# Decayed neighbour aggregation: another order of steps, other transfer sizes, and small moves between engines

### What does this kernel compute?

```python
support = input @ weight
mask = (adj != 0).astype(support.dtype)
rank = jnp.cumsum(mask, axis=1)
deg = rank[:, -1:]
k = jnp.minimum(deg, 100.0)
pos = rank - (deg - k)
w = mask * jnp.where(pos > 0, 0.5 ** (k - pos), 0.0)
out = w @ support + bias
result = layernorm(x + out)      # over 64 columns, no scale, no shift
```

### Which lines change?

The order of the chunks after step 16 is now 0 and two of the other three, in turn, so that chunk 0 comes every third step (before, from step 48 to 97, after two and three steps in turn). Transfers are of 4 steps until step 88, then 16 of 2 steps and 12 of 1 step (before: 4 steps until step 116, then 4 and 8). The residuals stand at steps 12, 20, 28 and 36 (before 40, 52, 64 and 76). The first `weigh` stands ahead of two copies of the support, chunk 2 is copied by ScalarE, the warm-up has 12 matmuls for 14, and the reciprocal root of chunks 2 and 3 is the sum of two terms, which leaves out one step of the sequence behind ScalarE's Sqrt.

```diff
@@ -15,12 +15,15 @@
             steps.append((left[c], c))
             left[c] -= 1
 
-    for n in range(12):
+    for n in range(4):
         take(0, 1, 2, 3)
-    for n in range(10):
-        take(0, 1, 0, 2, 3)
+    other = 0
     while left[0] >= 0:
-        take(0, 1, 2, 3)
+        take(0, 1 + other % 3, 1 + (other + 1) % 3)
+        other += 2
+    while other % 3:
+        take(1 + other % 3)
+        other += 1
     while left[1] >= 0:
         take(1, 2, 3)
     assert left == [-1] * 4
@@ -29,7 +32,7 @@
 
 def _pieces(steps):
 
-    sizes = [2, 2] + [4] * ((steps - 4 - 20) // 4) + [2] * 4 + [1] * 8
+    sizes = [2, 2] + [4] * ((steps - 4 - 48) // 4) + [2] * 16 + [1] * 12
     firsts = [4 + sum(sizes[:n]) for n in range(len(sizes))]
     assert firsts[-1] + 1 == steps
     return list(zip(firsts, sizes))
@@ -71,9 +74,9 @@
     WRING = 8
     LAG = 2
     H = C // 2
-    WARM = 14
-    SINGLES = STEPS - 8
-    COPY0, TURN0, SQUARE0 = 104, 108, 111
+    WARM = 12
+    SINGLES = STEPS - 12
+    COPY0, TURN0, SQUARE0 = 106, 110, 113
     sched = _schedule(NB)
     pieces = _pieces(STEPS)
     final = [max(s for s in range(STEPS) if sched[s][1] == c) for c in range(CH)]
@@ -82,8 +85,8 @@
         if b < NB - 1:
             before[s] = max(e for e in range(s) if sched[e][1] == c)
             after[before[s]] = s
-    assert final == [98, 129, 130, 131]
-    RES0, RES_STEP = 40, 12
+    assert final == [100, 129, 130, 131]
+    RES0, RES_STEP = 12, 8
     LSB = 128
     TAG = 2 ** 14
     SELF = TAG - LSB
@@ -234,7 +236,7 @@
                              base=0, pattern=[[-1, 2 * D]], channel_multiplier=1).then_inc(centre_done, 1)
             gp.memset(ident[:], 0.0).then_inc(ident_done, 1)
             gp.memset(mhalf[:], -0.5).then_inc(mhalf_done, 1)
-            gp.memset(eps[:], EPS / 4).then_inc(mhalf_done, 1)
+            gp.memset(eps[:], 4 * EPS).then_inc(mhalf_done, 1)
             pool.wait_ge(ident_done, 1)
             gp.affine_select(out=ident[:], in_=ident[:], compare_op=ALU.not_equal, fill=1.0, base=0,
                              pattern=[[-1, P]], channel_multiplier=1).then_inc(ident_done, 1)
@@ -310,10 +312,10 @@
                 last.then_inc(multiplied, 1)
 
             def turn(c):
-                if c == 1:
-                    pe.wait_ge(copied_act, 1)
+                if c in (1, 2):
+                    pe.wait_ge(copied_act, c)
                 else:
-                    pe.wait_ge(copied, (1, 0, 2, 3)[c])
+                    pe.wait_ge(copied, 1 if c == 0 else 2)
                 for n in range(TC // 2):
                     last = nc.tensor.transpose(h_ps[c][:, n].rearrange("p h d -> p (h d)"),
                                                hT[:, c, n * P:(n + 1) * P], ident[:])
@@ -378,6 +380,7 @@
             support_copy(4, bits[:, 1, 0:2 * D], 3)
             act.wait_ge(biased, 1)
             nc.scalar.copy(bias_c[:], bits[:, 1, H:H + 1]).then_inc(bias_out, 1)
+            weigh(0)
             support_copy(2, sums[:, 1], 4)
             support_copy(3, sums[:, 0], 5)
             def square(c):
@@ -385,17 +388,18 @@
                 nc.scalar.activation(sq[:, c * TC:(c + 1) * TC, :].rearrange("p (n h) d -> p n h d", h=2), h_ps[c],
                                      ACT.Square).then_inc(squared, 1)
 
-            for s in range(STEPS):
+            for s in range(1, STEPS):
                 weigh(s)
                 if s == SQUARE0:
                     square(0)
-            act.wait_ge(multiplied, final[1] + 1)
-            nc.scalar.activation(hT[:, 1], sums[:, 1], ACT.Identity, bias=bias_c[:, 0:1]).then_inc(copied_act, 1)
+            for c in range(1, 3):
+                act.wait_ge(multiplied, final[c] + 1)
+                nc.scalar.activation(hT[:, c], sums[:, c], ACT.Identity, bias=bias_c[:, 0:1]).then_inc(copied_act, 1)
             for c in range(1, CH):
                 square(c)
             act.wait_ge(summed, 3)
             act.wait_ge(mhalf_done, 2)
-            nc.scalar.activation(root[:], ss[:, 2 * TC:], ACT.Sqrt, scale=0.25 / D, bias=eps[:, 0:1]).then_inc(rooted, 1)
+            nc.scalar.activation(root[:], ss[:, 2 * TC:], ACT.Sqrt, scale=4.0 / D, bias=eps[:, 0:1]).then_inc(rooted, 1)
             act.wait_ge(powered, 2)
             for n in range(TC // 2):
                 for h in range(2):
@@ -507,23 +511,21 @@
             dve.wait_ge(counted, STEPS)
             v.tensor_scalar(weights[(STEPS - 1) % WRING][:, H:], bits[:, (STEPS - 1) % 2, H:], start[:, 0:1], 0.0, ALU.add,
                             ALU.max).then_inc(weighed_dve, 1)
-            copy(2)
             copy(3)
             for c in range(1, CH):
                 sum_squares(c)
             tiles = slice(2 * TC, 4 * TC)
             dve.wait_ge(summed, 3)
-            v.tensor_scalar(var[:, tiles], ss[:, tiles], 1.0 / D, EPS, ALU.mult, ALU.add).then_inc(varied, 1)
+            v.tensor_scalar(var[:, tiles], ss[:, tiles], 4.0 / D, 4 * EPS, ALU.mult, ALU.add).then_inc(stepped, 1)
+            dve.wait_ge(stepped, 1)
+            v.reciprocal(inverse[:], var[:, tiles]).then_inc(stepped, 1)
             dve.wait_ge(rooted, 1)
-            v.reciprocal(inverse[:], root[:]).then_inc(stepped, 1)
-            dve.wait_ge(stepped, 1)
-            dve.wait_ge(varied, 1)
-            v.scalar_tensor_tensor(other[:], var[:, tiles], 0.25, inverse[:], ALU.mult, ALU.mult).then_inc(stepped, 1)
+            v.reciprocal(half[:], root[:]).then_inc(stepped, 1)
             dve.wait_ge(stepped, 2)
-            v.tensor_tensor(std[:], root[:], other[:], ALU.add).then_inc(stepped, 1)
-            dve.wait_ge(stepped, 3)
-            v.reciprocal(rstd[:, tiles], std[:]).then_inc(stepped, 1)
+            v.tensor_tensor(other[:], root[:], inverse[:], ALU.mult).then_inc(stepped, 1)
             dve.wait_ge(stepped, 4)
+            v.tensor_tensor(rstd[:, tiles], other[:], half[:], ALU.add).then_inc(stepped, 1)
+            dve.wait_ge(stepped, 5)
             norm(3)
             norm(2)
 
```

More of the change, by code:

```diff
@@ L138, in gnn_decay_resnorm_kernel @@
         other = sb("other", [P, 2 * TC], fp32)
-        std = sb("std", [P, 2 * TC], fp32)
+        half = sb("half", [P, 2 * TC], fp32)
         rstd = sb("rstd", [P, TILES], fp32)
@@ L180, in gnn_decay_resnorm_kernel @@
         summed = sem("summed")
-        varied = sem("varied")
         powered = sem("powered")
```

### What did one profiled run look like?

How to read it: one execution, slowest core, us unless ns; L and a number is a source line. 1 busy time by engine, 2 the same in 40 slices (tenths; PEclk the granted TensorE clock), 3 DMA queues, 4 the chain that set the end, 5 groups by cost and what they waited for, 6 DMA issues and landing times.

```text
span 181.6 us, 3784 instructions
## 1 busy us (share of the span) xinstructions
PE 166.9 (92%) x1402; PEld 81.9 (45%) x1402; DVE 146.9 (81%) x246; ACT 152.0 (84%) x154; POOL 14.7 (8%) x34
## 2 busy tenths in 40 slices
PE   7979989999999999999999999999899999999920
PEld 2656634444444355344534434444355444555520
DVE  4887889999998887768796785789699979989682
ACT  3279978888988599779969959989799989999852
POOL 6000000000000000000000000000000008930040
PEclk9999999999999999999999999999999999999995
DMA  5999999999999999999999999999999999993105
GB/s 189 428 438 440 415 440 426 413 433 422 437 410 440 426 419 433 429 420 422 437 426 419 437 422 429 422 433 426 424 424 429 406 426 416 404 411 121 58 2 173
DMA packets 7441, 70.04 MB, mean 386 GB/s; under 512 B 768, under 2 KB 1792, under 8 KB 3200
## 3 DMA queue, kind: packets, MB, share of 16 engines
q1 hardware_dynamic: 7152, 69.55, 91.3%
q10 hardware_dynamic: 272, 0.26, 0.4%
HBM read 68.76 MB, written 1.05 MB: 384 GB/s over the span
## 4 chain that ended last, share of the span: by engine, by line
PE 54%; DMA 24%; DVE 11%; ACT 4%; issue 2%; SPq 2%; DVEq 0%
PE sums L308 29%; DMA adj_sb<-in_adj_dram 24%; PE bits L289 21%; DVE marks L427 6%; PE sums L272 4%; ACT weights L371 3%; DVE marks L435 2%; DVE ss L474 1%; SPq L199 1%; DVE rest L448 1%; PE sums L318 1%; DVE hT L469 0%; DVE y L481 0%; ACT sq L385 0%; DVEq L101 0%
## 5 line engine op out<-in xcount | busy, mean ns | idle before, releaser
L371 ACT ACTIVATE weights<-bits,start 128x1024 int16<-128x1024 f32 x128 | 138.9, 1110 | 15.7 <-PE bits L289 14.0
L308 PE MATMUL sums<-weights,parts 128*64 128x512 bf16 x792 | 107.4, 379 | 0.0
L289 PE MATMUL bits<-marks,rule 128*64 128x512 bf16 x528 | 80.2, 382 | 5.7 <-DVE marks L435 4.1
L427 DVE TENSOR_SCALAR marks<-adj_sb 128x2048 bf16<-128x2048 f32 (+1 forms) x68 | 78.1, 1148 | 4.0 <-issue 3.4
L435 DVE TENSOR_SCALAR marks<-weights 1x1024 int16<-1x1024 int16 x128 | 49.8, 417 | 21.6 <-ACT weights L371 14.6
L308 PEld LDWEIGHTS sums<-weights,parts 128*64 128x64 bf16 x792 | 45.7, 110 | 39.8
L289 PEld LDWEIGHTS bits<-marks,rule 128*64 128x64 bf16 x528 | 27.3, 110 | 45.3 <-DVE marks L435 20.8
L247 POOL TENSOR_TENSOR sq<-sq 128x256 f32<-128x256 f32 (+5 forms) x6 | 6.5, 1078 | 146.5 <-ACT sq L385 146.1
L360 ACT ACTIVATE support<-sums,scale 128x512 f32<-128x512 f32 x4 | 2.7, 687 | 6.5 <-PE sums L266 6.5
L272 PE MATMUL sums<-xT_sb,centre 128*64 128x512 f32 x16 | 7.5, 1029 | 0.0
L324 PE MATMUL bits<-warm 128*128 128x512 bf16 x14 | 5.5, 572 | 1.2 <-DVE warm L451 1.2
(11 more groups left out here) (53 smaller groups left out, 27.3 us busy)
## 6 DMA issues: line engine op xcount, KB each, us to landing
adj_sb<-in_adj_dram SPq DMA_DIRECT2D x27, 2048.0 KB, 20.7
adj_sb<-in_adj_dram SPq DMA_DIRECT2D x6, 1024.0 KB, 20.0
adj_sb<-in_adj_dram SPq DMA_DIRECT2D x8, 512.0 KB, 20.2
out_dram<-y SPq DMA_DIRECT2D x3, 256.0 KB, 2.2
xT_sb<-in_xwb_dram SPq DMA_DIRECT2D x1, 571.5 KB, 5.5
xT_sb<-in_xwb_dram SPq DMA_DIRECT2D x1, 526.0 KB, 3.7
last_sb<-in_adj_last_dram SPq DMA_DIRECT2D x1, 512.0 KB, 4.5
out_dram<-y ACTq DMA_DIRECT2D x1, 256.0 KB, 2.8
```

The lines of the kernel that those rows point to most:

```text
L289: last = mm(bits[rows, s % 2, lo:lo + H], rule[:, rows], marks[s // 2 % MRING][:, m:m + H], start=True, stop=True)
L308: last = mm(sums[h * D:(h + 1) * D, c], parts[:, k, u, a], w[:, h * H:(h + 1) * H], start=(b == NB - 1 and a == 0), stop=(b == 0 and a == ...
L371: nc.scalar.activation(weights[s % WRING][:, 0:width], bits[:, s % 2, 0:width], ACT.Relu, bias=b0[:, 0:1]).then_inc(weighed, 1)
L427: v.tensor_scalar(marks[s // 2 % MRING][:, lo:lo + size * C], adj_sb[:, slot:slot + size].rearrange("p s e -> p (s e)"), 0.0, None, ALU.no ...
```

### How fast was the old version?

| what | value |
|---|---|
| time, median of 3 runs | 183.5 us (183.43 to 183.73) |
| profiled execution: its own time, its span | 183.34 us, 181.6 us |
| busy: TensorE, ScalarE, VectorE | 166.9, 152.0, 146.9 us |
| chain of waits by engine | PE 54%, DMA 24%, DVE 11%, ACT 4% |
| `mark` of two steps, mean; `carry`, mean | 1148 ns, 417 ns |
| `weigh`, mean | 1110 ns |
| `residual` in the chain | 1.71 us each, four of them at 60.72, 75.50, 91.02 and 106.51 us |
| places after 60 us where the chain goes PE, ACT, DVE, PE | five: 77.7, 102.0, 115.3, 126.9, 137.7 us |
| GB/s in the 36th to 38th of 40 slices of 4.54 us | 411, 121, 58 (the last is a store of 256 KB) |

### What was expected?

The prediction took the stream of adj as the floor, with compute lagging 3.7 us behind it. Its sum 3.7 - 0.6 (smaller transfers) - 0.3 (landing to mark) - 0.2 (remaining lag) = 2.6 us gave 180.9 us, range 180.0 to 182.4.

### Faster or slower?

Run time went down by 0.63%.

The changed kernel takes 182.42 us (182.25 to 182.67, six runs), the kernel before 183.62 us beside it. The ratio is 0.9937 with a 95% interval of 0.9924 to 0.9949, so it is 1.2 us faster (0.9 to 1.4), where 2.6 us were forecast. The profiled executions took 182.67 and 183.34 us, so the two traces show 0.7 us of it: their spans are 180.9 and 181.6 us.

A forecast was written before the change was run, and what follows sets the result against it.

The forecast's parts named there:

- the lag: End of the loop: compute about 3.0 us behind the data, TensorE 0.7 us more, 3.7 us in all.
- The stream ends at 164.8 us, so the compute is 3.0 us behind: End of adj stream: data ends about 164.8 us, last mark starts only at 167.83 us; compute about 3.0 us late.
- TensorE another 0.7 us behind: Last count of the loop: TensorE lags 0.7 us beyond the 3.0 us, its count starting at 169.71 us.
- Smaller transfers cost 0.6 us: Late adj stream: some 28 more steps in small pieces, at 415 GB/s against 425, cost 0.6 us, at most 0.8.
- Residuals and stalls took 11 us off the path, and so take the lag with them: Loop after step 40: residuals 6.8 us and chunk 0's carry waits 4.3 us; removing them should clear the 3.7 us lag.
- Landing to mark 0.3 us: End of the loop: from a transfer's landing to its mark takes 0.3 us, subtracted from the gain.
- The shorter root counts for nothing: Tail: shorter root gains about 0.2 us on VectorE, counted as nothing because ScalarE's chunk 1 norm ends then too.
- both paths: Tail: VectorE's path with the root and ScalarE's with chunk 1's norm, claimed to end at the same time.

### Why was the prediction wrong: the way was right, the lag was read five times too large?

The change made the kernel 1.2 us faster (ratio 0.9937, interval 0.9924 to 0.9949), where 2.6 us were forecast. The main cause is that the loop's floor is the landing of the last transfer, and the loop before was already within 0.6 us of it on VectorE and 1.2 us on TensorE. The last transfer of `adj` lands at 167.2 us before, the last mark started at 167.83 us and the last count at 169.71 us, 2.5 us behind the landing; in the changed kernel, which has no lag left on VectorE, the count still starts 1.3 us behind it. With two thirds of most products left out, which frees TensorE, the kernel before still took 182.44 us and the changed one 182.39 us (one run each), the changed kernel's own time within its spread: no more was there to be had from the compute on TensorE.

- **The stream ends at 164.8 us, so the compute is 3.0 us behind: this step failed.** The prediction divided the bytes of the last slice by the mean rate, as if all 16 DMA engines stopped together. They don't: their busy share falls from 0.84 at 163 us over 0.63, 0.20 and 0.10 to 0.07 in the microsecond from 167 us. The mark waits for the whole transfer. The last transfer's issue and time to landing (150.5 + 16.7 us) give 167.2 us, and so a lag of 0.6 us. The Trainium skill states on its page "DMA: Bandwidth & Descriptors", section "Why a DMA increments its semaphore by 16 and not by 1", that the engines finish independently and that only the full count means that all data landed. The drain in this trace agrees with that.
- **TensorE another 0.7 us behind: right.** From the last mark to its count 1.88 us became 1.27 us.
- **Smaller transfers cost 0.6 us: right as a cost, wrong as the whole of their effect.** The last landing is at 167.1, 167.2, 167.2 and 167.4 us in four traces with the old transfers and at 167.7, 167.8, 167.9 and 168.2 us in four with the new ones, between 0.6 and 0.7 us later in the mean. But with the old transfers put back into the changed kernel it took 183.02 us, 0.6 us more. There pieces of 4 steps come as a whole until 147 us; TensorE works without a gap from the first count of the last piece but one at 144.12 us, at about 1.1 us a step, and doesn't use the earlier landing: the last mark is 0.8 us behind it and the last count starts at 169.82 us for 169.47.
- **Residuals and stalls took 11 us off the path, and so take the lag with them: the stalls went, the sum was no measure.** With the old order and residual steps put back, the changed kernel took 182.86 us, 0.5 us more. What a stall in mid-loop costs is largely made up again later, as long as the data comes at 1.23 us a step and the engines need 1.1 us. Only what is left of it at the end counts. Nor did the residuals and stalls make the lag alone: from the last landing to the last count it is 2.5 us before, 2.6 us in the changed kernel with the old transfers, 1.8 us in it with the old order and residuals, and 1.3 us in the changed kernel. With pieces of 4 steps the new order takes nothing off the lag, and with the old order the small transfers take 0.7 us off it, about what their later landing costs. The loop gains from the two only together.
- **Landing to mark 0.3 us: too much.** In the trace after, the last mark starts at 168.20 us, with its landing at 168.2 us, and the marks that wait for their data start within 0.1 us of it.
- **The shorter root counts for nothing: wrong.** With the old root put back the changed kernel took 182.95 us, 0.5 to 0.6 us more; the new root alone in the kernel before made it 0.3 us faster. The prediction had both paths end together, which holds for the issues of the two last stores before (178.0 us on ScalarE, 178.1 us on VectorE), but not for their landings: 2.8 us and 3.2 us after them, so VectorE's path, which the whole change shortens by 0.41 us (from the end of the sums to the norms), was the last by about 0.4 us. In the changed kernel ScalarE's store lands last (177.8 + 2.7 us).

With the terms as measured the sum comes out for the two traces: mark's lag 0.6, less 1.0 for the later landing, plus 0.6 for TensorE behind the mark, plus 0.46 for the tail (span's end less start of the last count: 11.89 before, 11.43 after) makes 0.7 us, the difference of the spans. The medians differ by 0.5 us more; the profiled execution of the changed kernel was the slowest of its six, 0.25 us above their median, and its last landing of 168.2 us the latest of the four with these transfers, while that of the kernel before was 0.28 us below its median.

The worth of the three parts, each undone alone (0.6, 0.5 and 0.5 to 0.6 us), sums to more than the whole. Transfers and order are counted twice in it, since undoing either one loses most of what the two gain together. The root is worth 0.5 to 0.6 us when it is undone and 0.3 us alone; the traces show a wait of 0.2 to 0.3 us on VectorE in each of the two kernels that mix, the changed one with the old root and the one before with the new root, and none at these places in the two that don't: from the end of the sums to the norms it is 1.36 us before, 1.17 us with the new root alone, 1.53 us in the changed kernel with the old root and 0.95 us in the changed kernel.

What stays open: what makes VectorE wait in these two. The first weights ahead of two copies, the shorter warm-up and the copy of chunk 2 by ScalarE weren't run alone, and the lags stand on one trace of each kernel, two where only the root differs (2.5 and 2.6 us, 1.3 and 1.3 us).

### What carries over to other kernels?

Take the end of a stream from when its last transfer lands (issue plus time to landing), and not from bytes over mean rate: the difference was 2.4 us here, twice the whole gain. A stall in a loop that is faster than its data is paid only as far as it's left over at the end; count the lag at the last step, engine by engine. The size of the last transfers has two sides, a later landing and less work left behind it, and only the sum counts. Two changes that act on the same lag can be worth little alone and more together, so undo each one and compare the lags before adding up.

### What did the runs show of the hardware that wasn't expected?

The DMA engines drain over more than 3 us at the end of the stream (busy share 0.84 at 163 us, 0.07 at 167 us). They don't fall apart only there: between the first and the last landing of the 16 parts of one transfer there are 0.5 us in the transfer that is complete at 9.7 us, 1.8 us at 23 us, 2.0 us at 102 us, 2.9 us at 137 us and 3.3 us in the last (trace before); why isn't shown. Of two stores of 256 KB issued within 0.1 us of each other, one took 2.8 us and the other 3.2 us to land, where the stores issued at 169.7 and 177.5 us took 2.2 us. A mark that starts with its data took 0.69 us and the marks that found it there 0.67 us, so in a row of such marks the duration too tells whether they wait.
